# A GNN layer on one core: the table fill moved to SyncE, one product in plain float32, and the second small bias added by VectorE

## What was changed

The fill's 25 transfers are issued by SyncE, with at most four under way; from the fifth step on, the loads of edges are issued by ScalarE's queue. `zT` is kept in plain float32, so `ps_a` is one float32 product instead of three float32r passes, and VectorE's `zT_lo` is gone. The bias `bg2` is no longer put into `ps_g` by a float32r pass of ones; VectorE adds it in place to `h`, at the spot in its order where `zT_lo` was computed, and `x2 = ps_g + h` follows as before.

```diff
--- before.py
+++ after.py
@@ -95,19 +95,12 @@
         g2_col = sb("g2_col", [P, 1])
         b2_col = sb("b2_col", [P, 1])
         bg1_col = sb("bg1_col", [P, 1])
-        ones_f32 = sb("ones_f32", [P, P])
-        ones = sb("ones", [P, P], f32r)
         bg2_rows = sb("bg2_rows", [P, P])
-        bg2_hi = sb("bg2_hi", [P, P], f32r)
-        bg2_lo = sb("bg2_lo", [P, P])
-        bg2_row1 = sb("bg2_row1", [P, P])
-        bg2_parts = sb("bg2_parts", [P, ROWS], f32r)
+        bg2_tiles = sb("bg2_tiles", [P, ROWS])
         bf2_col = sb("bf2_col", [P, 1])
         bf1_col = sb("bf1_col", [P, HC])
         bf1_all = sb("bf1_all", [P, HC])
         wg1 = sb("wg1", [P, P])
-        wg1_hi = sb("wg1_hi", [P, P], f32r)
-        wg1_lo = sb("wg1_lo", [P, P], f32r)
         wg2 = sb("wg2", [P, P])
         wf1 = sb("wf1", [P, HIDDEN])
         wf1_g = sb("wf1_g", [P, HIDDEN])
@@ -121,6 +114,7 @@
         LEAD = 16
         ER, GR, SR = 4, 16, 12
         SPREAD = 2
+        FR = 4
         src_i = sb("src_i", [P, STEPS, TILES], i32)
         dst_i = sb("dst_i", [P, STEPS, TILES], i32)
         dst_f = sb("dst_f", [P, STEPS, TILES])
@@ -172,8 +166,7 @@
         var3 = sb("var3", [P, TILES])
         r3 = sb("r3", [P, TILES])
         nb3 = sb("nb3", [P, TILES])
-        zT_hi = sb("zT_hi", [P, ROWS], f32r)
-        zT_lo = sb("zT_lo", [P, ROWS], f32r)
+        zT = sb("zT", [P, ROWS])
         aT = sb("aT", [P, ROWS])
         x2 = [sb(f"x2_{k}", [P, TILES, P]) for k in range(2)]
         xn2 = [sb(f"xn2_{k}", [P, TILES, P]) for k in range(2)]
@@ -203,7 +196,7 @@
 
 
         params_in, weights_in, consts_set, ident_ready, prep = sem("params_in"), sem("weights_in"), sem("consts_set"), sem("ident_ready"), sem("prep")
-        bf1_folded, parts_ready, fill_ready, table_filled = sem("bf1_folded"), sem("parts_ready"), sem("fill_ready"), sem("table_filled")
+        bf1_folded, fill_ready, table_filled = sem("bf1_folded"), sem("fill_ready"), [sem(f"table_filled_{k}") for k in range(FR)]
 
         index_in, edge_in, gathered = sem("index_in"), [sem(f"edge_in_{k}") for k in range(ER)], [sem(f"gathered_{k}") for k in range(GR)]
         es_raw, es_mv, es_neg, es_u, es_raw2, es_mv2 = (sem(n) for n in ("es_raw", "es_mv", "es_neg", "es_u", "es_raw2", "es_mv2"))
@@ -215,7 +208,7 @@
         x_in, tab_in, stored = [sem(f"x_in_{k}") for k in range(XR)], sem2("tab_in"), sem2("stored")
         n_raw1, n_mv1, n_neg1, n_u, n_raw2, n_mv2 = (sem(n) for n in ("n_raw1", "n_mv1", "n_neg1", "n_u", "n_raw2", "n_mv2"))
         n_var1, n_var2, n_w, n_r12, n_h, n_z = (sem(n) for n in ("n_var1", "n_var2", "n_w", "n_r12", "n_h", "n_z"))
-        n_psz, n_zT, n_psa, n_aT, n_psg, n_x2, n_gelu_hi, n_gelu_lo, n_zlo = (sem(n) for n in ("n_psz", "n_zT", "n_psa", "n_aT", "n_psg", "n_x2", "n_gelu_hi", "n_gelu_lo", "n_zlo"))
+        n_hb, n_psz, n_zT, n_psa, n_aT, n_psg, n_x2, n_gelu_hi, n_gelu_lo = (sem(n) for n in ("n_hb", "n_psz", "n_zT", "n_psa", "n_aT", "n_psg", "n_x2", "n_gelu_hi", "n_gelu_lo"))
         n_raw3, n_mv3, n_var3, n_r3, n_nb3, n_xn2, n_res = (sem(n) for n in ("n_raw3", "n_mv3", "n_var3", "n_r3", "n_nb3", "n_xn2", "n_res"))
         n_psx, n_hi, n_lo, n_psh, n_gelu, n_used, n_yT, n_psy, n_y = (sem(n) for n in ("n_psx", "n_hi", "n_lo", "n_psh", "n_gelu", "n_used", "n_yT", "n_psy", "n_y"))
 
@@ -255,6 +248,13 @@
                     period(*(group(q + k, lap, 4 * first_lap + q + k) for k in (4, 3, 2, 1, 0)))
             for t in range(4 * last_lap, GROUPS):
                 period(*(group(t + k) if t + k < GROUPS else None for k in (4, 3, 2, 1, 0)))
+
+        def load_edges(eng, s):
+            k, parts = s % ER, parts_of(s)
+            first = s * ROWS
+            eng.dma_start(dst_row_i[k][0:parts, 0:parts * TILES],
+                          dst[first:first + parts * TILES].rearrange("(o n) -> o n", o=1).to_broadcast([parts, parts * TILES])).then_inc(edge_in[k], 16)
+            eng.dma_start(attr[k][0:parts, :, :], edge_attr[first:first + parts * TILES, :].rearrange("(p j) f -> p j f", j=TILES)).then_inc(edge_in[k], 16)
 
         block = ctx.enter_context(nc.Block())
 
@@ -284,24 +284,23 @@
                     sp.dma_start(there[:, 0:STEPS - 1, :], vector[0:whole].rearrange("(s p j) -> p s j", p=P, j=TILES)).then_inc(index_in, 16)
                     sp.dma_start(there[0:LAST_P, STEPS - 1, :], vector[whole:EDGES].rearrange("(p j) -> p j", j=TILES)).then_inc(index_in, 16)
 
-            def load_edges(s):
-                k, parts = s % ER, parts_of(s)
-                if s >= ER:
-
-                    sp.wait_ge(es_row, s - ER + 1)
-                    sp.wait_ge(es_attr, s - ER + 1)
-                first = s * ROWS
-                sp.dma_start(dst_row_i[k][0:parts, 0:parts * TILES],
-                             dst[first:first + parts * TILES].rearrange("(o n) -> o n", o=1).to_broadcast([parts, parts * TILES])).then_inc(edge_in[k], 16)
-                sp.dma_start(attr[k][0:parts, :, :], edge_attr[first:first + parts * TILES, :].rearrange("(p j) f -> p j f", j=TILES)).then_inc(edge_in[k], 16)
+            def fill_table(part):
+                if part == 0:
+                    sp.wait_ge(fill_ready, 1)
+                if part >= FR:
+                    sp.wait_ge(table_filled[part % FR], 16 * (part // FR))
+                part_rows = TABLE // FILL_PARTS
+                there = table[part * part_rows:(part + 1) * part_rows, :].rearrange("(p r) f -> p (r f)", p=P)
+                runs = part_rows // P // FILL
+                sp.dma_start(there.rearrange("p (r n) -> p r n", r=runs),
+                             fill_rows[:, :].rearrange("p (o n) -> p o n", o=1).to_broadcast([P, runs, FILL * P])).then_inc(table_filled[part % FR], 16)
 
             load_indices()
-            load_edges(0)
-            load_edges(1)
-            for s in range(2, STEPS):
-                load_edges(s)
-                if s == 9:
-                    load_weights()
+            for s in range(ER):
+                load_edges(sp, s)
+            for part in range(FILL_PARTS):
+                fill_table(part)
+            load_weights()
 
             def load_x(g):
                 if g.low >= XR:
@@ -342,7 +341,6 @@
             nc.gpsimd.memset(ident[:, :], 0.0)
             nc.gpsimd.memset(before[:, :], 1.0)
             nc.gpsimd.memset(ones_f[:, :], 1.0)
-            nc.gpsimd.memset(ones_f32[:, :], 1.0)
             nc.gpsimd.memset(neg_half[:, :], -0.5)
             nc.gpsimd.iota(dummy_row[:, :], [[1, TILES]], base=NODES, channel_multiplier=TILES,
                            allow_small_or_imprecise_dtypes=True).then_inc(consts_set, 1)
@@ -369,7 +367,8 @@
                 pool.wait_ge(es_where, s + 1)
                 pool.wait_ge(es_out, s + 1)
                 if s == 0:
-                    pool.wait_ge(table_filled, 16 * FILL_PARTS)
+                    for r in range(FR):
+                        pool.wait_ge(table_filled[r], 16 * len(range(r, FILL_PARTS, FR)))
                 else:
                     pool.wait_ge(scattered, 16 * TILES * s)
                 nc.gpsimd.nop(nofuse=True)
@@ -433,14 +432,6 @@
 
         @block.scalar
         def _(act):
-            act.wait_ge(fill_ready, 1)
-            part_rows = TABLE // FILL_PARTS
-            runs = part_rows // P // FILL
-            for part in range(FILL_PARTS):
-                there = table[part * part_rows:(part + 1) * part_rows, :].rearrange("(p r) f -> p (r f)", p=P)
-                nc.scalar.dma_start(there.rearrange("p (r n) -> p r n", r=runs),
-                                    fill_rows[:, :].rearrange("p (o n) -> p o n", o=1).to_broadcast([P, runs, FILL * P])).then_inc(table_filled, 16)
-
             def edge_period(stat, message, rows):
                 if message is not None:
 
@@ -450,6 +441,10 @@
                         act.wait_ge(es_same, s)
                     nc.scalar.activation(dst_row[0:parts, :, 0:parts],
                                          dst_row_i[s % ER][0:parts, 0:parts * TILES].rearrange("p (q j) -> p j q", j=TILES), ACT.Copy).then_inc(es_row, 1)
+                    if s + ER < STEPS:
+                        act.wait_ge(es_row, s + 1)
+                        act.wait_ge(es_attr, s + 1)
+                        load_edges(nc.scalar, s + ER)
                 if stat is not None:
 
                     s, k, parts = stat, stat % GR, parts_of(stat)
@@ -506,7 +501,7 @@
                     act.wait_ge(n_psz, gin.done())
                     if gin.low >= 1:
                         act.wait_ge(n_psa, gin.done(back=1))
-                    nc.scalar.activation(zT_hi[:, :], ps_zy[:, :], ACT.Copy).then_inc(n_zT, 1)
+                    nc.scalar.activation(zT[:, :], ps_zy[:, :], ACT.Copy).then_inc(n_zT, 1)
                 if gin:
 
                     g = gin
@@ -698,21 +693,13 @@
             nc.vector.tensor_tensor(wf1_lo[:, :], wf1_g[:, :], wf1_hi[:, :].bitcast(f32), ALU.subtract)
             for c in range(SPLIT):
```

(43 more changed lines are left out.)

## The program it belongs to

```python
h = jnp.maximum(_layernorm(x), 0.0)                 # x: 50000 x 128
# the layer, applied to h; 12500 edges, dst sorted
xn   = layernorm(h, g1, b1)
msg  = relu(xn[src] + edge_attr)
aggr = segment_sum(msg, dst, num_segments=50000)
z = (1.0 + eps_gin) * xn + aggr
z = relu(z @ Wg1 + bg1) @ Wg2 + bg2                 # 128 -> 128 -> 128
y = h + z
f = gelu(layernorm(y, g2, b2) @ Wf1 + bf1, approximate=False) @ Wf2 + bf2   # 128 -> 512 -> 128
out = x + (y + f)
```

## Where the time went without the edit

| what | value |
|---|---|
| median of 3 runs | 1318.81 us (1318.62 to 1320.43) |
| profiled execution, its own time / its span | 1317.18 us / 1315.3 us |
| edge stage and fill, up to the last scatter | about 0 to 365 us |
| window 400 to 700 us: VectorE, TensorE, ScalarE, GpSimd busy | 296.71, 296.13, 266.40, 277.96 us |
| period of the node stage (the same instruction at 863.29 and 872.69 us) | 9.40 us, 98 groups |
| L776 `zT_lo`, mean in 400 to 1000 us | 668 ns |
| L670 `attr_b` (add of two SBUF tiles of 128x512 float32), mean in 80 to 300 us | 673 ns |
| L935 to L937, three float32r passes: pitch | 0.23 us each |
| DMA engines' busy share, 20 to 80 us; bytes moved | 1.03; 405 to 415 GB/s |
| the fill's queue in the first 110 us: bytes, share of 16 engines | 26.22 MB, 59.7% |
| ScalarE's first instruction of the edge stage | after 69.0 us of issuing the fill |
| edge loads: bytes of one step | 2 x 256 KB |

### Its profile

The page is one execution under the profiler, slowest core; times in us unless marked ns, Lnnn a source line. Parts: engine busy times, 40 slices in busy tenths (PEclk is TensorE's granted clock), DMA queues, the critical chain, the costliest instruction groups (busy, mean ns, idle before and its releaser), DMA issues.

```text
span 1315.3 us, 26011 instructions
## 1 busy us (share of the span) xinstructions
PE 1076.5 (82%) x5566; PEld 833.3 (63%) x5566; DVE 1131.8 (86%) x5128; ACT 915.2 (70%) x1967; POOL 1127.2 (86%) x1192
## 2 busy tenths in 40 slices
PE   0047777624049999999999999999999999999998
PEld 0047766623037777777777777777777777777775
DVE  1089999926069999999999999999999999999992
ACT  0044444412039888889898888888888888888885
POOL 5777777786659999999999999999999999999995
PEclk9998788866559999999999999999999999999999
DMA  8996545533221222222222222322222222222221
GB/s 306 415 328 120 98 92 96 106 32 29 22 59 62 84 82 86 80 87 77 91 74 93 72 96 72 96 72 96 72 96 72 96 72 96 72 95 72 90 70 41
DMA packets 85986, 130.31 MB, mean 99 GB/s; under 512 B 20318, under 2 KB 34023, under 8 KB 85944
## 3 DMA queue, kind: packets, MB, share of 16 engines
q1 hardware_dynamic: 58280, 90.79, 21.7%
q0 software_dynamic: 20864, 12.85, 7.0%
q10 hardware_dynamic: 6800, 26.22, 5.0%
HBM read 71.47 MB, written 58.30 MB: 99 GB/s over the span
## 4 chain that ended last, share of the span: by engine, by line
DVE 57%; issue 24%; POOL 7%; ACTq 5%; DMA 3%; PE 3%; ACT 1%; DVEq 1%; SPq 0%; POOLq 0%
DVE raw L768 6%; POOL aggregate_table L377 6%; DVE z L825 6%; DVE w L799 6%; DVE raw L792 5%; DVE raw L743 5%; ACTq L441 5%; DVE y L727 4%; DVE x L738 3%; DVE mv L756 3%; DVE mv L781 3%; DMA aggregate_table<-sums,where_i 2%; DVE mv L806 2%; DVE same L622 2%; DVE ws L686 1%
## 5 line engine op out<-in xcount | busy, mean ns | idle before, releaser
L497 ACT ACTIVATE hT<-ps_h,bf_all 128x512 f32<-128x512 f32 x392 | 270.8, 692 | 7.1 <-PE ps_h L889 1.1
L393 POOL TENSOR_TENSOR hT_lo<-hT,hT_hi 128x512 fp32r<-128x512 f32 x196 | 246.3, 1277 | 3.3 <-ACT hT_hi L502 3.3
L425 POOL TENSOR_SCALAR xn<-x,r,nb 128x128 f32<-128x128 f32 x392 | 206.0, 537 | 19.8 <-POOL nb L419 19.8
L377 POOL DMA_INDIRECT aggregate_table<-sums,where_i x100 | 166.7, 1667 | 56.0 <-issue 28.9
L904 PE MATMUL ps_y<-hT,wf 128*128 128x512 f32 x392 | 200.4, 593 | 1.3 <-ACT hT L497 1.3
L410 POOL TENSOR_TENSOR r<-var,neg_half 128x8 f32<-128x8 f32 x98 | 162.6, 1660 | 18.0 <-DVE var L762 8.5
L889 PE MATMUL ps_h<-xT_hi,wf_hi 128*128 128x512 f32 x392 | 170.9, 436 | 1.0 <-DVE xT_lo L751 1.0
L825 DVE SCALAR_TENSOR_TENSOR z<-w,r,tab 128x128 f32<-128x128 f32 x392 | 119.4, 363 | 49.5 <-DMA tab<-aggregate_table 49.3
L889 PE MATMUL ps_h<-xT_lo,wf_hi 128*128 128x512 f32 x392 | 155.3, 396 | 0.0
L889 PE MATMUL ps_h<-xT_hi,wf_lo 128*128 128x512 f32 x392 | 154.5, 394 | 0.0
L502 ACT ACTIVATE hT_hi<-ps_h,bf_all 128x512 fp32r<-128x512 f32 x196 | 134.2, 684 | 0.0
(11 more groups left out here) (122 smaller groups left out, 2848.5 us busy)
## 6 DMA issues: line engine op xcount, KB each, us to landing
aggregate_table<-fill_rows ACTq DMA_DIRECT2D x25, 1024.0 KB, 19.8
xn<-x_dram SPq DMA_DIRECT2D x98, 256.0 KB, 2.9
tab<-aggregate_table SPq DMA_DIRECT2D x98, 256.0 KB, 2.7
out_dram<-y SPq DMA_DIRECT2D x98, 256.0 KB, 2.0
dst_row_i<-dst_dram SPq DMA_DIRECT2D x24, 256.0 KB, 3.6
attr<-edge_attr_dram SPq DMA_DIRECT2D x24, 256.0 KB, 4.4
aggregate_table<-sums,where_i POOLq DMA_INDIRECT x100
xs<-x_dram,src_i POOLq DMA_INDIRECT x64, 6.5
```

Of the source, the lines that this page charges most:

```text
L377: nc.gpsimd.indirect_dma_start(table, bass.IndirectOffsetOnAxis(where_i[k][0:parts, j:j + 1], 0), sums[k][0:parts, j, :], None, compute_op ...
L393: nc.gpsimd.tensor_tensor(hT_lo[:, c, :], hT[:, c, :], hT_hi[:, c, :].bitcast(f32), ALU.subtract).then_inc(n_gelu_lo, 1)
L425: last_xn2 = nc.gpsimd.tensor_scalar(xn2[g.slot(2)][:, j, :], x2[g.slot(2)][:, j, :], r3[:, j:j + 1], nb3[:, j:j + 1], ALU.mult, ALU.add)
L497: nc.scalar.activation(hT[:, c, :], ps_h[c % 3][:, :], ACT.Gelu, bias=bf1_all[:, c:c + 1]).then_inc(n_gelu, 1)
```

## Timing with the edit

The edit hardly moved the run time (+0.43%).

The changed kernel takes 1324.94 us (median of 7, 1323.99 to 1325.91) beside 1318.81 us before (1317.56 to 1320.54): ratio 1.0043, 95% interval 1.0032 to 1.0055, so 6 us slower. The profiled execution has a span of 1324.0 us beside 1315.3 us: 8.7 us apart, more than the medians, as the profiled execution before lay 1.6 us under its median and the one after 1.0 us over it.

A forecast was written before the change was run, and what follows sets the result against it. VectorE was taken to bound the node stage (0) and GpSimd's scatter chain, released by the fill, the edge stage: 6.5 us later against 5.6 and 1 to 2 us gained, net -1. Forecast 1318 us, range 1308 to 1333.

The forecast's parts named there:

- a node stage without gain or loss: Node stage, about 950 us: VectorE sets the 9.40 us period and its sum stays as it is; size 0.
- a later fill: Edge stage: early edge loads share the full DMA engines, so the fill, which releases the first scatter, ends about 6.5 us later.
- a head start for VectorE: Edge stage: edge work starts some 45 us earlier, removing 5.6 us of GpSimd's waits and 1 to 2 us of disturbance.
- the price of a step: Edge stage, during the fill: loading one step of edges, 0.5 MB, takes 1.3 us of the fill's queue.
- five more steps of edges: Edge stage: about five more steps loaded before the fill is done, making it end about 6.5 us later.
- scatters that waited for VectorE's indices: Edge stage, GpSimd's scatter chain: its waits for VectorE's indices, 5.6 us, vanish.
- less disturbance: Edge stage: VectorE, further ahead, disturbs GpSimd's scatters less, an estimated gain of 1 to 2 us.
- the new add takes the place and the time of the old subtraction: Node stage, VectorE: an add of the same shape replaces zT_lo (0.67 us), leaving VectorE's sum unchanged.
- the time taken from TensorE: Node stage: a 0.23 us pass and a wait of about 0.5 us go, but TensorE isn't the bound; worth nothing.
- VectorE's new add would be held: Node stage, slower rival: held until GpSimd's power ends, up to 0.4 us a period, about 1357 us; one chance in eight.
- the early edge loads would hardly delay the fill: Edge stage, faster rival: the scatter chain ends 7 to 10 us sooner, about 1310 us; no separate chance given.

## Review

### Why the prediction was wrong

It forecast 1318 us, no change worth measuring, from a node stage without gain or loss and an edge stage in which a later fill and a head start for VectorE about cancel. The kernel takes 1324.94 us beside 1318.81 us, ratio 1.0043 (1.0032 to 1.0055). In the profiled executions the terms are 11.3 us for a later first scatter, 4.7 us back in the chain of scatters and 1.9 us more from the first z to the last y; unrounded they add up to 8.6 of the 8.7 us between the two spans, and the medians are 6.1 us apart. The forecast had 6.5 us, 7 us and nothing.

**The main cause is the table's fill, which lands 11.3 us later.** The first scatter waits for the whole fill; it began at 93.88 us before and begins at 105.21 us after. The fill, the gathers and the edge loads share DMA engines that are full (share 1.03 and some 410 GB/s in either kernel). ScalarE used to be blocked by issuing the fill until 69 us, and so no edge work ran and few edges were loaded. With SyncE as the issuer, VectorE starts at 20 us and ScalarE at 22 us, and they ask for a new step of edges every 8.5 us. With these loads held back until the fill had landed, the changed kernel had its first scatter at 92.41 us and took 1318.78 us, beside 1318.24 us for the kernel before; the edge work paused with them. Adding other loads with the bytes of seven steps beside the fill of the old kernel, whose edge work did not start earlier, delayed its first scatter by 8.1 us and took the kernel from 1318.24 to 1327.5 us. The Trainium skill says the same of issuing engines in DMA: Bandwidth & Descriptors, Issuing engines are not separate DMA queues: transfers run on the same 16 engines whichever engine starts them. By that rule, moving the issue can free an issuer but adds no bandwidth, and the traces agree: 414 and 408 GB/s after, 415 and 414 before, in 20 to 40 and 40 to 60 us.

TensorE's granted clock is not the cause. From 0 to 370 us its mean was 0.82 before and 0.72 after, but it was 0.73 too in the changed kernel with the loads held back, which took 1318.78 us; from 400 to 1290 us it was 1.00 in all three.

**The step that failed is the size of the fill's delay.** The prediction had it right that early edge loads delay the fill, and the price of a step nearly so: 1.3 us, where ScalarE's queue shows 1.42 us a step and the run with other loads added 1.16 us. But it counted five more steps of edges before the end of the fill and came to 6.5 us. There were seven: the 49 us of head start are almost six steps at 8.5 us, and a fill that ends 11 us later lets in one more. Seven steps are 8.1 to 9.9 us at the two prices, an estimate. SyncE also begins the fill at 11.57 us instead of 7.09 us, behind the first edge loads; since the fill landed at 90.66 us with the loads held back, the new order costs under a microsecond. The remaining 1.4 to 3.2 us of the 11.3 us were not separated; weight loads that SyncE issues from 90.4 us on, some 0.4 MB by 105 us, run beside the last parts of the fill.

**The gain of the head start was put too high, and its reason was wrong.** The prediction gave it 5.6 us for scatters that waited for VectorE's indices, and 1 to 2 us for less disturbance, 7 us together. Measured, the chain of scatters is 4.7 us shorter after the change, and 6.4 us shorter with the fill's part alone. But the three waits named after the indices, 5.6 us together, were not waits for them. VectorE's index instructions before the change:

```profile
97.01 0.15 DVE L658 TENSOR_TENSOR where_i<-move,dst_f 128x4 int32<-128x4 f32 x1
105.54 0.15 DVE L658 TENSOR_TENSOR where_i<-move,dst_f 128x4 int32<-128x4 f32 x1
```

The second scatter step began at 105.95 us and uses the indices written at 97.01 us, the second set. The one at 105.54 us is the third set, and stands in the label only because it ended shortly before. The instruction waits for three things: these indices, the sums of its step, which ScalarE had written by 99.75 us, and the landing of the first step's scatters, which is the one that is left. The other two waits with this label are alike: the fifth and the twelfth step, at 140.86 and 217.92 us, use indices written at 122.92 and 182.84 us. After the change a wait of 2.2 us stands at the second step with the same label, although its indices had been written at 48.71 us:

```profile
117.53 1.62 POOL L376 DMA_INDIRECT aggregate_table<-sums,where_i  x1 [2.22 <-DVE where_i L653]
```

What makes the chain shorter is not isolated. It is 262 to 264 us where the edge work runs through from 20 us on (the changed kernel, and the old one with the fill's part alone), and 268 to 270 us in the four kernels where it does not (the old one, the same with the other loads, with the node stage's part alone, and the changed one with its loads held back). The labelled waits of scatters for DMA and for indices between the first and the last scatter add up to 16 us (13.8 and 2.2) in place of 23.9 us (18.3 and 5.6), and 2.6 us more are now labelled with ScalarE: 5.3 us less in all, so the shorter chain lies in these waits. Why some landings come too late and others don't was not tried.

**The node stage was forecast to cost nothing, and costs 1 to 2 us.** That the new add takes the place and the time of the old subtraction held: 669 ns beside 668 ns, and a period of 9.4 us in either kernel. That the time taken from TensorE is worth nothing held too; its wait for GpSimd's `xn` went up in place of that for zT_lo (420 to 1280 us, before and then after; total us, times, longest):

```profile
PEld ps_a L935 <- DVE zT_lo L776: 38.0, 70, 0.6
PEld ps_x L871 <- POOL xn L425: 30.1, 91, 0.4
```

```profile
PEld ps_x L856 <- POOL xn L424: 82.6, 91, 1.0
```

What was missed is the start of the pipeline, where VectorE isn't full yet: the add waits for `h`, which ScalarE computes after `zT`, 1.59 us in place of 0.44 us at the first group. With the node stage's part alone the kernel took 1320.16 us beside 1318.24 us, ratio 1.0015 (1.0006 to 1.0025). From the first z to the last y the traces with it are 1.3 us longer on average, of which the later start of the add, 1.1 us at the first group, is the part that the trace shows.

**Neither rival came true.** One was that VectorE's new add would be held until GpSimd's elementwise power beside it is done; it was given one chance in eight and 1357 us. The add starts 0.6 us into the power's 1.65 us and takes 0.67 us. The other, on the faster side with about 1310 us, was that the early edge loads would hardly delay the fill; the fill came 11.3 us later.

### What to carry to other kernels

Where the DMA engines are full and one transfer gates the chain that ends last, waking other engines earlier can harm it: their loads take bandwidth from the transfer that everything waits for. Here that cost 11.3 us, and the head start gave back 4.7 us. Count the loads that will be let in until the gate's new end, not its old one, as a later end lets in more. And a wait labelled with one releaser should be checked against the number of the item that is waited for, before its time is booked as a gain.

### What the runs showed of the hardware

In this kernel it depends on GpSimd's operation, and not on where the operands lie alone, whether VectorE is held up beside it. VectorE's small L762 of the kernel before, two SBUF inputs, takes 1.00 us and ends with GpSimd's add of 128x512 elements; at the start of the node stage, where no such add runs beside it, the same instruction takes 0.16 us:

```profile
374.14 0.16 DVE L762 SCALAR_TENSOR_TENSOR var<-var,mv 128x4 f32<-128x4 f32 x1
```

GpSimd's power of 128x8 elements also reads SBUF, and VectorE's new add with two SBUF inputs runs beside it unhindered in 0.67 us. Nor is the power delayed: it takes 1.65 us in all 94 periods from 400 to 1290 us, before the change as after it. The Trainium skill, SBUF — State Buffer, Who interferes with whom, says that a VectorE instruction with two SBUF inputs contends with a GpSimd instruction that reads SBUF, and that the pair of ports is an exclusive lock. The first case agrees; in the second the lock can't have been held for all of the 1.65 us, so here the measurement decides.
